# Attention logits as three rounded 64-row products in place of one fp32 product, with new instruction orders

## The chip, the cores and the metric

One Trainium2 chip, all 8 cores, one program on each. The batch of 32 is cut into 4 batches for each core; nothing is exchanged. The metric is the device time of the slowest core in microseconds (us). Engines: PE is TensorE, DVE VectorE, ACT ScalarE, POOL GpSimd, SP the engine that issues the DMAs.

## The reference

What is computed, for x and ctx of 32 x 64 x 512 (batch, channel, position), 8 heads of 64:

```
q = layernorm(x);  k = v = ctx
qh = softmax_over_head_channels(Wq @ q) * 64**-0.5
kh = softmax_over_positions(Wk @ ctx);  vh = Wv @ ctx
context = kh @ vh.T (per head);  out = Wo @ (context.T @ qh) + bo
x1 = x + out / max(norm(out), 1e-12) * g * 8
W_eff = U*relu(S*alpha+beta) @ Vh (top 64) + U_tail*S_tail @ Vh_tail + rank-4 term
y = x1 + layernorm(x1) @ W_eff.T + bias
```

The inputs and the output are fp32. (The kernel's layernorm before the last product is folded: W_eff has its row means taken out, and 1/std is applied at the end.)

## The kernel before

Two batches of 64 channels fill the 128 partitions; a core has two such pairs (p = 0, 1). A pair has four key tiles (128 rows of Wk each) and four query chunks (128 positions each), so there are 8 key units and 8 query units u, each with two halves b = 0, 1, one per batch of the pair: 16 key softmaxes k and 16 query softmaxes v.

A key unit: `k_logit` (L421) multiplies, for each b, 64 rows of Wk (stationary, 64x128) with 64 rows of the context (moving, 64x512) into PSUM bank ps_kl[b]. Half b sits on partitions 64b to 64b+63 (`rows_of`), so the two products of a unit lie in different row halves of the array. DVE takes the row maximum (`k_maximum`), ACT the exponential with its sum (`k_exponent`), PE transposes the result in four pieces (`k_turn`) and ACT copies it to ekT (`k_copy`). A query unit: `q_logit` (L467) does the same with x_nrm as stationary and Wq as moving operand into ps_q[b]. DVE takes maxima by head, subtracts (`q_subtract`, from v = 4 on; for the first four, PE subtracts by a small product, `q_shift`), ACT exponentiates, DVE sums and inverts (`q_total`, `q_inverse`), POOL normalises (`q_norm`), PE transposes (`q_turn`), ACT copies (`q_copy`). Unit u's logits need the PSUM banks of the unit before: `k_logit(u)` waits for k_exponent up to 2u-1, `q_logit(u)` for the subtractions up to v = 2u-1.

`m_product` (ekT with ctxT), `g_product` and `o_all`/`o_part` make the attention output (ps_o), all as pairs of 64-column products. Beside them ACT, DVE and POOL prepare V and U of the feed-forward part: each is split into a rounded part (`V_hi`, fp32r) and the rest (`V_lo`), and `w_product` (L556) adds three products hi.hi + lo.hi + hi.lo in the rounded format. The tail (`square_sum`, `norm_rows`, `o_normal`, `residual`, `x1_turn`, `ffn_all`, `ffn_half`, `y_sum`) is the norm, the residual, the feed-forward product (again three rounded ones) and the output.

Each engine runs a fixed list of steps in the order of a table (TENSOR_ORDER, SCALAR_ORDER, VECTOR_ORDER, POOL_ORDER); semaphores link them. A step that waits holds up all behind it on its engine. SP issues all loads at the start in one fixed list: c_in (first pair), wk_sb in two parts (columns 0 to 127, then 128 to 511), x_pair, wq_sb, vo_sb, and so on. x_nrm is made by x_stats, x_moments, x_variance, x_centre (DVE), x_rstd (POOL) and x_normal (ACT, L638).

Of the kernel before, what the change touches and what calls it, by code (L numbers as in the profile page):

```python
# [51 lines left out]
def ordered(steps):  # L52
# [11 lines left out]
    w_product4 w_product5 w_product6 w_product7 q_turn12 w_product8 w_product9 w_product10 q_turn13 w_product11
    w_product12 q_turn14 w_product13 x1_turn0 q_turn15 o_part1 o_part2 o_part3 square_sum1 square_sum2 w_product14
    w_product15 square_sum3 norm_rows1 norm_rows2 norm_rows3 ffn_all0 ffn_all1 x1_turn1 x1_turn2 x1_turn3 ffn_all2
    ffn_all3 ffn_half0 ffn_half1 ffn_half2 ffn_half3 ffn_half4 ffn_half5 ffn_half6 ffn_half7
""")
SCALAR_ORDER = ordered("""
    k_exponent0 k_exponent1 k_copy0 x_normal0 k_copy1 k_exponent2 k_exponent3 k_copy2 q_exponent0 q_exponent1  # L70
    k_copy3 k_exponent4 k_exponent5 k_copy4 q_exponent2 q_exponent3 q_copy0 k_exponent6 k_copy5 k_exponent7 k_copy6
    q_copy1 v_sum0 k_copy7 q_exponent4 q_exponent5 k_exponent8 q_copy2 k_exponent9 v_centre0 k_copy8 q_copy3
    x_normal1 q_exponent6 q_exponent7 k_copy9 q_copy4 k_exponent10 k_exponent11 v_sum1 q_copy5 k_copy10 q_exponent8
    q_exponent9 m_copy0 q_copy6 k_copy11 k_exponent12 k_exponent13 q_copy7 k_copy12 v_sum2 rank_sum0 q_copy8
    k_exponent14 k_exponent15 k_copy13 q_exponent10 u_high0 k_copy14 q_exponent11 v_centre1 k_copy15 q_copy9 v_high0
    v_high1 o_square0 u_high1 u_high2 v_sum3 rank_right0 q_exponent12 m_copy1 q_copy10 v_centre2 v_centre3 v_high2
    u_high3 v_high3 o_bias0 q_exponent13 q_copy11 w_high0 q_exponent14 q_exponent15 q_copy12 q_copy13 q_copy14
    w_high2 x1_high0 q_copy15 o_bias1 o_square1 o_square2 o_bias2 o_bias3 o_square3 w_high3 x1_high1 x1_high2
    x1_high3
""")  # L80
VECTOR_ORDER = ordered("""
    k_maximum0 k_maximum1 x_stats0 x_moments0 x_variance0 x_centre0 k_maximum2 k_maximum3 vo_scale0 vo_scale1
    q_maximum0 q_maximum1 x_stats1 k_maximum4 x_moments1 k_maximum5 q_total0 singular0 q_total1 q_inverse0
    q_maximum2 q_maximum3 q_inverse1 k_maximum6 q_total2 k_maximum7 q_total3 q_inverse2 q_inverse3 q_maximum4
    q_maximum5 q_subtract4 q_subtract5 k_maximum8 k_maximum9 x_centre1 q_total4 x_variance1 q_inverse4 q_maximum6
# [942 lines left out]
```

## Time and profile before

| | us |
|---|---|
| median of 3 runs | 92.04 (91.21 to 92.37) |
| the profiled execution | 91.61 |
| its span, first to last instruction, slowest core | 90.1 (cores 88.5 to 90.1) |
| PE busy | 80.7 |
| DVE busy | 64.0 |
| ACT busy | 57.0 |
| POOL busy | 36.9 |

### The profile page before, as it was taken

What the parts mean: (1) busy time and instruction counts of PE and PEld (TensorE: products, weight loads), DVE (VectorE), ACT (ScalarE), POOL (GpSimd) and SP (SyncE); (2) the same over time, 40 slices, a digit from 0 to 9 for tenths busy, and PEclk for the clock granted to TensorE, in tenths of its full rate; (3) what the DMA queues carried; (4) which work ended last, traced back from release to release, by engine and by line L of the source; (5) the groups of instructions that cost most, each with busy time, mean ns of one, the idle gap of its engine ahead of it and who ended that gap; (6) DMA issues with size and microseconds to landing.
All of it is one profiled execution on the core that took longest, in us unless ns stands there. A gap on an engine that the chain in (4) does not pass through costs nothing.

```text
span 90.1 us, 1925 instructions; the slowest of 8 cores (88.5 to 90.1 us)
## 1 busy us (share of the span) xinstructions
PE 80.7 (90%) x513; PEld 50.2 (56%) x513; DVE 64.0 (71%) x143; ACT 57.0 (63%) x124; POOL 36.9 (41%) x46
## 2 busy tenths in 40 slices
...
DMA packets 2386, 5.66 MB, mean 63 GB/s; under 512 B 388, under 2 KB 900, under 8 KB 2120
## 3 DMA queue, kind: packets, MB, share of 16 engines
...
q14 instruction: 6, 0.05, 0.2%
HBM read 5.02 MB, written 0.52 MB: 62 GB/s over the span
## 4 chain that ended last, share of the span: by engine, by line
PE 72%; DMA 8%; issue 5%; DVE 3%; ACT 3%; POOL 2%; SPq 1%; DVEq 1%; POOLq 1%; ACTq 0%
PE ps_kl L571 13%; PE ps_q L480 10%; DMA x_pair<-first 8%; PE ps_qt L495 8%; PE ps_m L452 8%; PE ps_kt L438 7%; PE ps_kl L429 7%; PE ps_o L501 5%; PE ps_m L463 2%; PE ps_m L501 2%; PE ps_kl L579 2%; ACT eq L664 2%; PE ps_kt L533 1%; PE ps_kl L574 1%; DVE st L917 1%
## 5 line engine op out<-in xcount | busy, mean ns | idle before, releaser
L354 POOL TENSOR_TENSOR qn<-eq,rec_q 128x512 f32<-128x512 f32 x16 | 16.6, 1042 | 30.1 <-DVE rec_q L805 29.5
L769 DVE TENSOR_REDUCE neg_max_k<-ps_kl 128x1 f32<-128x512 f32 x16 | 10.4, 682 | 6.0 <-PE ps_kl L429 6.0
L647 ACT ACTIVATE ek<-ps_kl,neg_max_k 128x512 f32<-128x512 f32 x16 | 11.0, 702 | 5.0 <-DVE neg_max_k L769 5.0
L672 ACT ACTIVATE qT<-ps_qt 128x512 f32<-128x512 f32 x16 | 9.6, 600 | 5.2 <-PE ps_qt L495 5.2
L801 DVE TENSOR_REDUCE sum_q<-eq 128x8 f32<-128x512 f32 x16 | 10.6, 677 | 2.1 <-ACT eq L667 1.6
L438 PEld LDWEIGHTS ps_kt<-ident,ek 128*128 128x128 f32 x64 | 7.0, 140 | 7.9 <-issue 7.6
L438 PE MATMUL ps_kt<-ident,ek 128*128 128x128 f32 x64 | 10.0, 279 | 1.0 <-ACT ek L647 0.7
L653 ACT ACTIVATE ekT<-ps_kt 128x512 f32<-128x512 f32 x16 | 9.6, 602 | 1.3 <-PE ps_kt L438 1.2
L480 PE MATMUL ps_q<-wq_sb,x_nrm 64*128 64x512 f32 x32 | 9.0, 638 | 1.4 <-ACT eq L664 0.9
L429 PE MATMUL ps_kl<-c_in,wk_sb 64*128 64x512 f32 x32 | 9.0, 638 | 1.1 <-DMA wk_sb<-first 0.8
L495 PE MATMUL ps_qt<-ident,qn 128*128 128x128 f32 x64 | 9.9, 278 | 0.0
L495 PEld LDWEIGHTS ps_qt<-ident,qn 128*128 128x128 f32 x64 | 7.3, 141 | 4.0 <-issue 3.4
L790 DVE TENSOR_TENSOR eq<-ps_q,neg_max_f 128x512 f32<-128x512 f32 x12 | 7.9, 684 | 1.0 <-POOL qn L354 0.8
L784 DVE TENSOR_REDUCE neg_max_f<-ps_q 128x8 f32<-128x512 f32 x12 | 7.8, 679 | 0.0
L667 ACT ACTIVATE eq<-eq 128x512 f32<-128x512 f32 x12 | 7.2, 632 | 0.9 <-DVE eq L790 0.9
L452 PE MATMUL ps_m<-ekT,ctxT 128*64 128x512 f32 x32 | 7.5, 598 | 0.0
L571 PE MATMUL ps_kl<-U_hi,V_hi 128*128 128x512 f32 x16 | 6.8, 423 | 0.2 <-POOL V_lo L360 0.2
L382 POOL TENSOR_TENSOR rnorm<-ssq_c,minus_half 128x2 f32<-128x2 f32 (+2 forms) x4 | 4.0, 1016 | 6.9 <-DVE ssq_c L893 6.9
L626 PE MATMUL ps_kt<-U_hi 128*128 128x512 f32 x12 | 4.8, 560 | 1.9 <-DVE U_hi L954 1.9
L571 PE MATMUL ps_kl<-U_lo,V_hi 128*128 128x512 f32 x16 | 6.3, 394 | 0.0
L571 PE MATMUL ps_kl<-U_hi,V_lo 128*128 128x512 f32 x16 | 6.3, 393 | 0.0
L360 POOL TENSOR_TENSOR V_lo<-v_sb,V_hi 128x512 fp32r<-128x512 f32 x4 | 5.5, 1398 | 0.0
...
## 6 DMA issues: line engine op xcount, KB each, us to landing
...
```

What stands on the lines that cost most here:

```text
L354: pool.tensor_tensor(qn[v % 2][:], eq[v % 3][:], rec_q[:, v, :].unsqueeze(2).to_broadcast([P, HEADS, DH]), ALU.mult).then_inc(q_norm, 1)
L429: last = pe.matmul(ps_kl[b][:], wk_sb[rows_of(b), at], c_in[rows_of(b), p, :], start=True, stop=True)
L438: last = pe.transpose(ps_kt[:, j * P:(j + 1) * P], ek[k % 4][:, j * P:(j + 1) * P], ident[:])
L452: last = pe.matmul(ps_m[b * C:(b + 1) * C, :], ctxT[:, 2 * p + b, j, :], ekT[2 * p + b][:, j, :], start=(j == 0), stop=(j == CHUNKS - 1))
L480: last = pe.matmul(ps_q[b][:], x_nrm[rows_of(b), p, at], wq_sb[rows_of(b), :], start=True, stop=True)
L495: last = pe.transpose(ps_qt[:, t * P:(t + 1) * P], qn[v % 2][:, 2 * t:2 * t + 2, :], ident[:])
L571: pe.matmul(ps[:], a[:, r, i * P:(i + 1) * P], b[:, r, :], start=(r == 0 and a is V_hi and b is U_hi), stop=False)
L647: act.activation(ek[k % 4][:], ps_kl[k % 2][:], ACT.Exp, bias=neg_max_k[:, k:k + 1], accum_out=sum_k[:, b // 2, t, b % 2:b % 2 + 1]).then_ ...
L653: act.activation(ekT[b][:, :, t * P:(t + 1) * P], ps_kt[:].rearrange("p (j n) -> p j n", j=CHUNKS), ACT.Copy).then_inc(k_sb[0], 1)
L672: act.activation(qT[b][:, :, j * P:(j + 1) * P], ps_qt[:].rearrange("p (t n) -> p t n", t=TILES), ACT.Copy).then_inc(q_sb[0], 1)
L769: dve.tensor_reduce(neg_max_k[:, k:k + 1], ps_kl[k % 2][:], AX.X, ALU.max, negate=True).then_inc(k_max, 1)
L801: dve.tensor_reduce(sum_q[:, v, :], eq[v % 3][:], AX.X, ALU.add).then_inc(q_sum, 1)
```

## The change

Context, x, Wk and Wq are each split: a rounded copy (type F32R, made by ACT) and the rest (rounded again, made by DVE; for the second context pair by POOL). A logit product becomes three rounds in the rounded format, each a pair of 64-row products, six instructions in place of two. x_nrm is gone; ACT writes x_hi in its place, and DVE computes x_lo. The new operand tiles take their room from tiles of the tail (o_sq, o_sb, o_nrm, x1, x1T_hi, x1T_lo share storage with them). All four order tables are new.

```
-                if u < 2:
-                    pe.wait_ge(wk_in[u], 16)
-                if t == 0:
-                    pe.wait_ge(c_landed[p], 16)
-                for b in range(2):
-                    last = pe.matmul(ps_kl[b][:], wk_sb[rows_of(b), at], c_in[rows_of(b), p, :], start=True, stop=True)
+                for w, c in ((WkT_hi, c_hi), (WkT_lo, c_hi), (WkT_hi, c_lo)):
+                    if u < 2 and c is c_hi:
+                        pe.wait_ge(wk_hi_ok if w is WkT_hi else wk_lo_ok, u + 1)
+                    if t == 0 and w is WkT_hi:
+                        pe.wait_ge((c_hi_ok if c is c_hi else c_lo_ok)[p], 1)
+                    for b in range(2):
+                        last = pe.matmul(ps_kl[b][:], w[rows_of(b), at], c[rows_of(b), p, :],
+                                         start=(w is WkT_hi and c is c_hi), stop=(c is c_lo))
...
-                    pe.wait_ge(wq_in, 16)
+                    pe.wait_ge(wq_lo_ok, 1)
                 if j == 0:
-                    pe.wait_ge(x_nrm_ok, p + 1)
+                    pe.wait_ge(x_lo_ok, p + 1)
...
-                for b in range(2):
-                    last = pe.matmul(ps_q[b][:], x_nrm[rows_of(b), p, at], wq_sb[rows_of(b), :], start=True, stop=True)
+                for x, w in ((x_hi, WqT_hi), (x_lo, WqT_hi), (x_hi, WqT_lo)):
+                    for b in range(2):
+                        last = pe.matmul(ps_q[b][:], x[rows_of(b), p, at], w[rows_of(b), :],
+                                         start=(x is x_hi and w is WqT_hi), stop=(w is WqT_lo))
...
+            def wk_high(i):
+                act.wait_ge(wk_in[i], 16)
+                cols = WK_PARTS[i]
+                act.activation(WkT_hi[:, cols], wk_sb[:, cols], ACT.Copy).then_inc(wk_hi_ok, 1)
+            def wq_high(_):
+                act.wait_ge(wq_in, 16)
+                act.activation(WqT_hi[:], wq_sb[:], ACT.Copy).then_inc(wq_hi_ok, 1)
+            def c_high(p):
+                act.wait_ge(c_landed[p], 16)
+                act.activation(c_hi[:, p, :], c_in[:, p, :], ACT.Copy).then_inc(c_hi_ok[p], 1)
...
+            def c_low(p):
+                dve.wait_ge(c_hi_ok[p], 1)
+                dve.tensor_tensor(c_lo[:, p, :], c_in[:, p, :], c_hi[:, p, :], ALU.subtract).then_inc(c_lo_ok[p], 1)
+            def wk_low(i):
+                dve.wait_ge(wk_hi_ok, i + 1)
+                cols = WK_PARTS[i]
+                dve.tensor_tensor(WkT_lo[:, cols], wk_sb[:, cols], WkT_hi[:, cols], ALU.subtract).then_inc(wk_lo_ok, 1)
+            def wq_low(_):
+                dve.wait_ge(wq_hi_ok, 1)
+                dve.tensor_tensor(WqT_lo[:], wq_sb[:], WqT_hi[:], ALU.subtract).then_inc(wq_lo_ok, 1)
...
+            def x_low(p):
+                dve.wait_ge(x_hi_ok, p + 1)
+                dve.scalar_tensor_tensor(out=x_lo[:, p, :], in0=x_cen[:, p, :], scalar=rstd1[:, p:p + 1], in1=x_hi[:, p, :],
+                                         op0=ALU.mult, op1=ALU.subtract).then_inc(x_lo_ok, 1)
```

Of the tables, one line of TENSOR_ORDER before and now:

```
-    rank_left0 q_turn10 q_logit7 g_product1 norm_rows0 q_turn11 w_product0 w_product1 w_product2 w_product3
+    square_sum0 q_turn9 w_product0 w_product1 w_product2 q_logit7 g_product1 norm_rows0 q_turn10 w_product3
```

The start of ACT's list before: the first exponentials (ek) come first of all.

```order
L730 ACTIVATE scratch<-U_hi 128x1
L647 ACTIVATE ek,sum_k<-ps_kl,neg_max_k 128x512 x2
L653 ACTIVATE ekT<-ps_kt 128x4x128
L641 ACTIVATE x_nrm<-x_cen,rstd 128x512
L653 ACTIVATE ekT<-ps_kt 128x4x128
```

The same place now:

```order
L762 ACTIVATE scratch<-U_hi 128x1
L668 ACTIVATE c_hi<-c_in 128x512
L660 ACTIVATE WkT_hi<-wk_sb 128x128
L660 ACTIVATE WkT_hi<-wk_sb 128x384
L679 ACTIVATE ek,sum_k<-ps_kl,neg_max_k 128x512 x2
L685 ACTIVATE ekT<-ps_kt 128x4x128
L664 ACTIVATE WqT_hi<-wq_sb 128x512
L673 ACTIVATE x_hi<-x_cen,rstd 128x512
```

Three rounded copies stand ahead of the first exponential, the third of them on the second part of wk_sb, and a fourth ahead of x_hi.

PE around the last query logits (unit 7) before; ps_q<-wq_sb,x_nrm are the logits, ps_m<-ekT,ctxT is m_product, ps_kl<-U,V are w_product:

```order
L452 MATMUL ps_m<-ekT,ctxT 64x512 x8
L533 MATMUL ps_kt<-batch_of,o_sq 128x2 x4
L609 MATMUL ps_kl<-Bm_r,R_r 68x512
L495 MATMUL ps_qt<-ident,qn 128x128 x4
L480 MATMUL ps_q<-wq_sb,x_nrm 128x512 x2
L463 MATMUL ps_m<-VO,M_sb 64x128 x8
L543 MATMUL ps_kt<-ident,rnorm 64x128 x8
L495 MATMUL ps_qt<-ident,qn 128x128 x4
```

And now, from the third product of V and U on:

```order
L590 MATMUL ps_kl<-U_hi,V_hi 128x512
L590 MATMUL ps_kl<-U_hi,V_lo 128x512
L590 MATMUL ps_kl<-U_lo,V_hi 128x512
L498 MATMUL ps_q<-WqT_hi,x_hi 128x512 x2
L498 MATMUL ps_q<-WqT_hi,x_lo 128x512 x2
L498 MATMUL ps_q<-WqT_lo,x_hi 128x512 x2
L480 MATMUL ps_m<-VO,M_sb 64x128 x8
L562 MATMUL ps_kt<-ident,rnorm 64x128 x8
L514 MATMUL ps_qt<-ident,qn 128x128 x4
```

Nine products of the feed-forward weights (w_product0 to 2, of which the last three are shown) now stand ahead of the last query logits; one q_turn that stood ahead of them now stands behind.

DVE where it subtracts the maxima for v = 12 and 13 (eq0 and eq1 from ps_q0 and ps_q1), on which the last query logits wait, before:

```order
L784 TENSOR_REDUCE neg_max_f0<-ps_q0 128x8
L784 TENSOR_REDUCE neg_max_f1<-ps_q1 128x8
L790 TENSOR_TENSOR eq0<-ps_q0,neg_max_f0 128x512
L790 TENSOR_TENSOR eq1<-ps_q1,neg_max_f1 128x512
L840 SCALAR_TENSOR_TENSOR U_lo<-u_sb,cols_sb,U_hi 128x512 x3
```

And now:

```order
L935 CAST rb_r<-ps_kl0 68x512
L927 SCALAR_TENSOR_TENSOR vr_r<-r4_sb,vr_mean,vr_r 4x512
L834 TENSOR_REDUCE neg_max_f0<-ps_q0 128x8
L938 TENSOR_TENSOR rb_r<-ps_kl0,rb_r 4x512
L890 SCALAR_TENSOR_TENSOR U_lo<-u_sb,cols_sb,U_hi 128x512 x2
L943 TENSOR_SCALAR ssq_c<-ps_kt 128x8
L871 TENSOR_SCALAR g8<-cols_sb 128x1
L834 TENSOR_REDUCE neg_max_f1<-ps_q1 128x8
L840 TENSOR_TENSOR eq0<-ps_q0,neg_max_f0 128x512
L859 RECIPROCAL rec_k<-sum_k 128x8
L840 TENSOR_TENSOR eq1<-ps_q1,neg_max_f1 128x512
```

The U_lo, vr_r and rb_r steps that stood behind the second subtraction now stand ahead of it.

## Rows read from the trace of the kernel before

**Rows 1.** Windows of core 1: four stretches of the span, busy time by engine

```profile
core 1: us, PE busy (x) PEld busy (x) DVE busy (x) ACT busy (x) POOL busy (x), PEclk, DMA share, GB/s
0.00:22.58 22.58, 17.35 (x100) 9.66 (x101) 13.37 (x29) 11.43 (x25) 4.79 (x14) 1.00 0.80 223
22.58:55.90 33.32, 33.17 (x191) 16.29 (x191) 30.69 (x67) 31.97 (x72) 12.37 (x13) 1.00 0.01 2
55.90:86.80 30.90, 30.20 (x225) 24.28 (x224) 19.11 (x47) 13.62 (x28) 19.77 (x20) 1.00 0.02 5
86.80:90.10 3.30, 0.00 (x0) 0.00 (x0) 0.88 (x2) 0.00 (x0) 0.00 (x0) 1.00 0.35 124
```

**Rows 2.** The page's chain that ended last, shares of the span by engine

```profile
PE 72%; DMA 8%; issue 5%; DVE 3%; ACT 3%; POOL 2%; SPq 1%; DVEq 1%; POOLq 1%; ACTq 0%
```

**Rows 3.** Groups of PE instructions: key logits, m_product, w_product; busy us, mean ns

```profile
L429 PE MATMUL ps_kl<-c_in,wk_sb 64*128 64x512 f32 x32 | 9.0, 638 | 1.1 <-DMA wk_sb<-first 0.8 <-issue 0.2
...
L452 PE MATMUL ps_m<-ekT,ctxT 128*64 128x512 f32 x32 | 7.5, 598 | 0.0
...
L571 PE MATMUL ps_kl<-U_hi,V_lo 128*128 128x512 f32 x16 | 6.3, 393 | 0.0
```

**Rows 4.** Timeline of one key unit on PE; start us, us, records; PEld is the weight load

```profile
37.07 1.13 PE L429 MATMUL ps_kl<-c_in,wk_sb 64*128 64x512 f32 x4
37.60 0.59 PE L429 MATMUL ps_kl<-c_in,wk_sb 64*128 64x512 f32 x2
37.17 0.19 PEld L429 LDWEIGHTS ps_kl<-c_in,wk_sb 64*128 64x128 f32 x2
38.12 0.42 PEld L495 LDWEIGHTS ps_qt<-ident,qn 128*128 128x128 f32 x4 [0.76 <-issue]
38.13 0.66 PE L495 MATMUL ps_qt<-ident,qn 128*128 128x128 f32 x4
```

**Rows 5.** Timeline: two rounded full-array products of w_product in a row

```profile
59.58 0.39 PE L571 MATMUL ps_kl<-U_hi,V_lo 128*128 128x512 f32 x1
59.81 0.40 PE L571 MATMUL ps_kl<-U_lo,V_hi 128*128 128x512 f32 x1
```

**Rows 6.** The start: Wk's loads, first exponential, query units 0 and 2, second pair of maxima

```profile
wk_sb<-first SPq DMA_DIRECT2D x1, 192.0 KB, 7.3
...
1.50 0.89 SPq L321 DMA_DIRECT2D wk_sb<-first  x2
8.33 0.69 ACT L647 ACTIVATE ek<-ps_kl,neg_max_k 128x512 f32<-128x512 f32 x1 [5.03 <-DVE neg_max_k L769]
13.19 1.13 PE L480 MATMUL ps_q<-wq_sb,x_nrm 64*128 64x512 f32 x4 [0.50 <-ACT x_nrm L641]
19.19 1.29 DVE L784 TENSOR_REDUCE neg_max_q<-ps_q 128x8 fp32r<-128x512 f32 x2
22.58 1.13 PE L480 MATMUL ps_q<-wq_sb,x_nrm 64*128 64x512 f32 x4 [0.24 <-ACT eq L664]
```

**Rows 7.** DVE from q_maximum2 to q_subtract13: window, longest wait, U_lo, VO; then q_logit7

```profile
19.19:53.37 34.18, 30.77 (x67) 1.00 0.05 21
DVE sum_q L801 <- ACT eq L667: 1.6, 2, 1.0
53.28 2.07 DVE L840 SCALAR_TENSOR_TENSOR U_lo<-u_sb,cols_sb,U_hi 128x512 fp32r<-128x512 f32 x3
L763 DVE TENSOR_SCALAR VO<-ps_o 64x256 f32<-64x256 f32 x2 | 0.8, 422 | 0.1
55.89 0.70 PE L480 MATMUL ps_q<-wq_sb,x_nrm 64*128 64x512 f32 x2
```

**Rows 8.** Rounded copy on ACT and rest on POOL, as made for V

```profile
L687 ACT ACTIVATE V_hi<-v_sb 128x512 fp32r<-128x512 f32 x4 | 2.4, 625 | 0.0
L360 POOL TENSOR_TENSOR V_lo<-v_sb,V_hi 128x512 fp32r<-128x512 f32 x4 | 5.5, 1398 | 0.0
```

More of the change, by code:

```diff
@@ L63 @@
-    rank_left0 q_turn10 q_logit7 g_product1 norm_rows0 q_turn11 w_product0 w_product1 w_product2 w_product3
[L64 to L67, printed above, removed]
+    k_turn3 q_logit1 k_turn4 k_logit3 q_shift2 q_shift3 q_turn0 k_turn5 q_logit2 k_turn6 q_turn1 k_logit4 k_turn7
@@ L72 @@
[L72 to L76, printed above, removed]
@@ L80 @@
+    q_copy12 x1_high0 q_copy13 o_square1 o_bias1 w_high2 q_copy14 w_high3 q_copy15 o_bias2 o_square2 o_square3
+    o_bias3 x1_high1 x1_high2 x1_high3
 """)
 VECTOR_ORDER = ordered("""
[L82 to L84 removed]
@@ L95 @@
-    x1_moments1 x1_low2 x1_low3 x1_variance1 y_sum0 y_sum1 y_sum2
+    wk_low0 c_low0 k_maximum0 k_maximum1 wk_low1 x_stats0 x_moments0 x_variance0 x_centre0 k_maximum2 wq_low0 x_low0
+    k_maximum3 vo_scale0 q_maximum0 q_maximum1 x_stats1 k_maximum4 k_maximum5 q_total0 q_total1 q_inverse0
+    q_maximum2 q_maximum3 x_moments1 q_inverse1 k_maximum6 k_maximum7 q_total2 q_total3 rank_scale0 q_inverse2
+    q_inverse3 q_maximum4 x_variance1 q_maximum5 q_subtract4 q_subtract5 vo_scale1 k_maximum8 k_maximum9 x_centre1
@@ L193, in xattn_ffn @@
         c_in = sb("c_in", [P, PAIRS, N])
-        x_nrm = sb("x_nrm", [P, PAIRS, N])
+        c_hi = sb("c_hi", [P, PAIRS, N], F32R)
+        c_lo = sb("c_lo", [P, PAIRS, N], F32R)
+        x_hi = sb("x_hi", [P, PAIRS, N], F32R)
+        x_lo = sb("x_lo", [P, PAIRS, N], F32R)
         ctxT = sb("ctxT", [P, BATCH, CHUNKS, C])
```

86 lines of the change are left out of this document (51 added, 35 removed).

## The prediction

> **What bounds the kernel now.** I read the windows first. From 22.58 us, where the third query unit's logits start, to 86.80 us PE is busy 33.17 of 33.32 us and 30.20 of 30.90 us [rows 1]; the chain that ended last is 72% PE [rows 2]. So PE's work counts one for one from 22.58 us on. But the second window also shows ACT at 31.97 and DVE at 30.69 of the same 33.32 us: three engines are near their limit there, and a PE that gets faster by over 4% meets ACT, one that gets faster by 8% meets DVE. Before 22.58 us PE is busy 17.35 of 22.58 us, and the start is a chain through loads, DVE and ACT. The clock is full in every window (granted 1.00), the level of 2.4 GHz.
>
> **The saving in a logit unit.** A unit takes PE 1.06 us: it starts at 37.07 and the transpose behind it at 38.13 [rows 4]. Inside, the two row halves start together, in two waves of two records, at 37.07 and 37.60, 0.53 apart; the four weight loads are done by 37.36, the second two (at 37.17) beside running products, so only the first wave waits for weights, about 0.10. A wave lasts 0.43: m_product's pairs of the same length keep 7.5 us over 16 pairs, 0.47 with their entries [rows 3]. The next step's weights load only at 38.12, after 0.76 us idle, which is the exit: 38.13 less 37.60 less 0.43, 0.10. So 0.10 + 2 x 0.43 + 0.10 = 1.06.
>
> A rounded full-array product of the same 512 columns follows the one before it after 59.81 - 59.58 = 0.23 us [rows 5]. The trace shows no rounded product of 64 rows. Three waves at that spacing give 0.10 + 0.69 + 0.10 = 0.88 us, 0.18 less than 1.06. Bounds: at half a plain wave each (0.215) a unit is 0.84, 0.22 less; if the halves don't run beside each other, six products of 0.23 make it 1.58, 0.52 more. I take 0.88, as both halves did start together in the fp32 waves, and the row for the spacing has the new type and length. Ten units from 22.58 us on: 10 x 0.18 = 1.8 us (2.2 at the low bound).
>
> Leaving and entering a mode is paid in these 0.10s. The order now changes between full-array, row-half and column-half steps 48 times, before 45 (counted in the two tables): at 0.10 to 0.15 each, +0.3 to 0.45, take 0.3. The Trainium skill, TensorEngine Tiling (Array Packing), Key Properties, says that a change of tiling mode, not of tile, drains TensorE, which speaks against the change; the idle loader and the late weights at 38.12 [rows 4] agree, and the sum has it already in the 0.10s.
>
> **What is added elsewhere.** ACT makes four new copies (Wk in two parts, Wq, context of two pairs: five instructions) of up to 0.63 [rows 8], about 2.5 us, of which only one of 0.5 lies behind 13 us. x_hi replaces x_nrm at the same price. POOL gets one rest of 1.40 [rows 8] ahead of q_norm2, in a stretch where it is busy 12.37 of 33.32 us [rows 1]: hidden. No DMA moves.
>
> **The start.** ACT's third copy stands ahead of all exponentials and waits for the second part of Wk. Its issue begins at about 1.97 (the second half of 1.50 + 0.89) and lands 7.3 later, at 9.3 [rows 6]. The copy of 384 columns takes some 0.5, so the first exponential starts at about 9.8 instead of 8.33. Behind it: k_logit1, then on DVE k_maximum2, Wq's rest and x_lo (0.7 each), and q_logit0 at about 14.4 instead of 13.19, +1.2. Up to query unit 2 this shrinks: the four units between give back 4 x 0.18 = 0.7, and VO's second scaling (two of 0.42 [rows 7]) has left this stretch of DVE. I put q_logit2 at 22.85, +0.3, and DVE's q_maximum2 at 20.2, +1.0 against 19.19 [rows 6]. At best both are even with before; at worst +1.2 stays.
>
> **DVE's queue in the middle.** q_logit7 waits for q_subtract13. Before, DVE ran from q_maximum2 at 19.19 to the end of q_subtract13 at 53.37, 34.18 us with 30.77 busy [rows 7], and q_logit7 started at 55.89, 2.5 us later: DVE had slack. Now seven full-width steps more stand ahead of q_subtract13 (x_lo of pair 1, three U_lo, vr_r's rest, the two rb_r steps) at 2.07/3 = 0.69 [rows 7], 4.8 us; VO 0.84; five small ones 0.4; one q_total and q_inverse less, -0.8: +5.3. Without any idle DVE ends q_subtract13 at 20.2 + 30.8 + 5.3 = 56.3. PE alone would be at q_logit7 at 55.9 + 0.3 (start) - 9 x 0.18 + 2.07 (nine products of 0.23 moved ahead) - 0.44 (q_turn10 behind) + 0.1 (mode) = 56.3. The two are level, and DVE decides by its idle time, of which it had 34.18 - 30.77 = 3.4 before, 1.6 of it waiting for ACT's exponentials with nothing else at hand [rows 7]. Most of that was free, as PE did not wait. Bounds 0 and 3.4; I take 0.7, nearer the low end, since the added steps depend on nothing of the softmax and stand where the waits were. What queues behind q_logit7 on PE is g_product1 and all the rest. q_logit7 then starts at 57.0.
>
> **From q_logit7 to the end.** Before 30.9 us to 86.80 with 0.7 idle. Now less one unit 0.18, less 2.07, plus 0.44, plus 0.2 for modes: 29.3. I leave 0.1 more for waits in the tail: with the products of V and U now all ahead of q_turn15, only the feed-forward products fill PE while the last norm is made. PE ends at 86.4, 0.4 earlier. The 3.3 us behind it stay [rows 1].
>
> **Sum.** Against the profiled execution's own 91.61 (span 90.1, 1.5 around it): -0.4 gives 91.2. The three runs have a median of 92.04 and a low of 91.21, so that execution is a usual one; a change of 2%, 1.8 us, is about what a measurement of this kernel can tell from none.
>
> **Rivals.** A: PE's gain comes through whole. The DVE waits vanish, the start is even, waves are 0.215: q_logit7 starts at 56.3 - 0.3 - 9 x 0.04 = 55.6, the end comes at 85.0, 1.8 earlier: 89.8; if the start's four units show as well (0.4), 89.4. For it: orders can place filler under each wait. Against: ACT at 31.97 and DVE at 30.69 of 33.32 [rows 1], and 5.3 us more work for DVE before q_logit7. Chance 0.22, of 2% or more.
>
> B, the slower side: DVE keeps its idle of 3.4 between q_maximum2 and q_subtract13. Then q_logit7 starts at 59.7, PE stands for 3.4 us in all at the query logits, and the end is 2.3 later: 93.9. It decides from 1.1 us of idle on (loss) and from 2.9 us (over 2%). For it: sums and inverses wait for ACT by construction, and ACT is just as full. Chance 0.12.
>
> C: the rounded halves do not overlap, 1.58 a unit. PE reaches q_logit7 at 56.3 + 9 x 0.70 = 62.6 and ends 5.9 later than before: 97.5. Against: the fp32 halves start together [rows 4]. Chance 0.04. The milder form, weights waited for in each wave (0.10 more for two of three), gives 1.09 a unit, no saving: q_logit7 at 58.2, the end at 87.8, 1.0 later, 92.6; chance 0.05. A page puts packing below its full factor: the Trainium skill, TensorE: Matmul & The Clock Gate, Part 3, Measured speedup, gives 3.07 for four row tiles of 512 columns. By that share (0.77) a wave would be 0.28 and a unit 1.04, an estimate from that page, and the time that of this milder form; the fp32 waves at 0.43 for two halves [rows 4] show no such loss.
>
> **How the numbers follow.** The likeliest, 91.2 with its own range of 89.9 to 92.8 (idle of 0 to 2 us on DVE, the start by 0.3 either way), has 0.57; A 0.22; B 0.12; C 0.04 and its milder form 0.05. A is the faster side, B, C and a small part of the milder form and of the likeliest the slower: faster 0.22, same 0.60, slower 0.18. The range takes the low end from A (89.5) and reaches upwards to B's (93.8).
>
> **What would show it.** Right: logit records of one wave starting together, a unit at 0.84 to 0.90; first exponential near 9.8, q_logit0 near 14.4, q_logit2 near 22.9; q_subtract13 ending at 56 to 58 with q_logit7 right behind it, and PE waits on DVE's subtractions that before did not exist. Wrong: a unit over 1.0 (saving), DVE idle over 2 us ahead of q_subtract13 (B), q_logit7 bound by nothing but PE (A), or a last exponential or q_turn that waits for V's and U's steps on ACT or POOL, whose order I only summed.

## The result, and the profile after

The changed kernel takes 95.09 us (median of four runs, 95.0 to 97.32); the kernel before took 92.0 beside it (91.21 to 92.37). Two further executions on record took 94.01 and 95.31. The ratio is 1.033, with a 95% interval of 1.024 to 1.042: slower, and the time lies outside the forecast range of 89.5 to 93.8. On a second chip it was 95.93 against 91.99, ratio 1.032 (1.027 to 1.038). The ratios leave disturbed runs out, so they can differ from the ratio of two medians (there 1.043, 3.9 us, in place of some 3.0). The profiled execution took 97.32 us, since on core 0 the clock fell and its span is 95.7; the other seven spans are 90.7 to 93.1, where before all eight were 88.5 to 90.1. So I read core 1 (91.5) for the usual course, core 7 (90.7) for the best, and core 0 for what ended last.

Windows of core 1 after, cut where [rows 1] are cut by meaning: to the third query unit, to q_logit7, and from there to 87.90, shortly before PE's last product ends at 88.7.

```profile
core 1: us, PE busy (x) PEld busy (x) DVE busy (x) ACT busy (x) POOL busy (x), PEclk, DMA share, GB/s
0.00:22.62 22.62, 16.96 (x112) 11.00 (x113) 15.56 (x32) 14.53 (x32) 6.01 (x15) 1.00 0.76 222
22.62:60.08 37.46, 34.08 (x212) 19.33 (x213) 36.83 (x72) 34.69 (x76) 17.79 (x16) 1.00 0.01 2
60.08:87.90 27.82, 27.82 (x216) 22.73 (x217) 18.07 (x45) 10.43 (x23) 14.76 (x17) 1.00 0.01 1
```

The middle is 37.46 us long in place of 33.32, PE stands idle in it for 3.4 us, and the engine that is full is DVE, 36.83 of 37.46. Nine of V's and U's products have been moved from the tail ahead of q_logit7, which gives back a part: q_logit7 to PE's last product is 28.6 us in place of 30.9. The page's chain of the slowest core, to be read against [rows 2], has PE at half its former share:

```profile
PE 35%; DVE 17%; DMA 15%; issue 12%; SPq 7%; ACT 7%; DVEq 1%; POOL 1%; ACTq 0%; POOLq 0%
DMA v_sb<-v_t 15%; PE ps_kl L590 9%; DVE neg_max_f L834 4%; PE ps_qt L514 4%; PE ps_kl L598 3%; PE ps_q L598 3%; DVE sum_q L851 3%; PE ps_q L498 3%; DVE eq L840 3%; SPq L337 2%; DVE neg_max_k L819 2%; PE ps_m L520 2%; PE ps_kl L445 2%; ACT ek L679 1%; PE ps_kt L562 1%
```

The load of V, which was not on the chain before, has 15% of it. It enters on ACT, where the new order puts v_sum0, the first reader of V, ahead of q_exponent2 (before: behind q_copy1, at 25.92 us without a wait). The timelines of ACT on core 0 and core 7 after, v_sum0 alone:

```profile
22.75 0.63 ACT L710 ACTIVATE x1b<-v_sb 128x512 f32<-128x512 f32 x1 [2.86 <-DMA v_sb<-v_t]
...
20.00 0.63 ACT L710 ACTIVATE x1b<-v_sb 128x512 f32<-128x512 f32 x1 [0.28 <-DMA v_sb<-v_t]
```

The other cores wait 0 (core 6) to 2.23 us there. The starts of the query logits show who loses it (from each core's timeline of PE):

| | wait for V | q_logit0 | q_logit1 | q_logit2 | q_logit7 | span |
|---|---|---|---|---|---|---|
| before, core 7 | none | 12.64 | 17.15 | 21.85 | 55.15 | 89.4 |
| before, core 1 | none | 13.19 | 17.88 | 22.58 | 55.89 | 90.1 |
| after, core 7 | 0.28 | 12.95 | 17.14 | 21.83 | 59.27 | 90.7 |
| after, core 1 | 1.16 | 12.85 | 17.04 | 22.62 | 60.08 | 91.5 |
| after, core 3 | 2.23 | 13.13 | 17.31 | 23.97 | 61.52 | 93.1 |
| after, core 0 | 2.86 | 13.12 | 17.30 | 24.58 | 64.16 | 95.7 |

From q_logit1 to q_logit2 it is 4.5 us on core 6, which does not wait, 4.7 on core 7 and 7.3 with the longest wait, and on cores 7, 1 and 3 all that follows is level: 37.4 to 37.6 from q_logit2 to q_logit7. Core 0 lost 2.1 us more there. Its windows:

```profile
20.00:22.50 2.50, 1.59 (x12) 1.23 (x10) 1.37 (x3) 0.00 (x0) 2.26 (x2) 1.00 0.50 197
22.50:24.58 2.08, 0.00 (x0) 0.03 (x1) 0.52 (x1) 1.83 (x5) 0.00 (x0) 0.77 0.17 59
24.58:30.00 5.42, 5.42 (x22) 3.63 (x23) 4.54 (x13) 3.97 (x10) 2.59 (x3) 0.50 0.02 8
30.00:32.50 2.50, 2.50 (x18) 1.64 (x18) 2.02 (x4) 1.75 (x4) 0.00 (x0) 0.91 0.00 0
```

PE does nothing from 21.6 to 24.58 (2.99 us by its timeline), first while ACT waits for V, then for the exponentials behind v_sum0. Before that gap ends the granted clock falls, and behind it the clock (the column behind POOL) is 0.50, the level of 1.2 GHz, until past 30 us.

The logit unit itself did what it should. One query unit on PE, core 1, with its weight loads, as in [rows 4]:

```profile
36.09 0.50 PE L498 MATMUL ps_q<-WqT_hi,x_hi 64*128 64x512 f32 x2
36.43 0.40 PE L498 MATMUL ps_q<-WqT_hi,x_lo 64*128 64x512 f32 x2
36.66 0.40 PE L498 MATMUL ps_q<-WqT_lo,x_hi 64*128 64x512 f32 x2
36.99 0.66 PE L514 MATMUL ps_qt<-ident,qn 128*128 128x128 f32 x4
36.09 0.19 PEld L498 LDWEIGHTS ps_q<-WqT_hi,x_hi 64*128 64x128 f32 x2 [0.17 <-issue]
36.20 0.19 PEld L498 LDWEIGHTS ps_q<-WqT_hi,x_lo 64*128 64x128 f32 x2
```

The two halves of each wave start together, the second wave's weights load beside the first, and the unit takes 0.90 us in place of 1.06.

Last, DVE. From the start of q_maximum2 at 18.41 to the end of q_subtract13 at about 60.0 it is 41.61 us with 39.99 busy on core 1, before 34.18 with 30.77 [rows 7]. Groups of that stretch after, those that changed most (mean ns behind the comma):

```profile
L890 DVE SCALAR_TENSOR_TENSOR U_lo<-u_sb,cols_sb,U_hi 128x512 fp32r<-128x512 f32 x3 | 3.7, 1247 | 0.0
...
L927 DVE SCALAR_TENSOR_TENSOR vr_r<-r_sb,vr_mean,vr_r 4x512 fp32r<-4x512 f32 x1 | 1.3, 1335 | 0.0
...
L920 DVE SCALAR_TENSOR_TENSOR Bm_r<-r_sb,r_tmp,Bm_r 4x512 fp32r<-4x512 f32 x1 | 1.2, 1204 | 0.0
L900 DVE TENSOR_TENSOR r_tmp<-r_sb,r_tmp 68x1 f32<-68x1 f32 x1 | 1.0, 959 | 0.0
```

The same instructions took 742, 741, 740 and 142 ns before. And the timelines of DVE and POOL on core 1 where it is worst:

```profile
54.90 2.92 DVE L890 SCALAR_TENSOR_TENSOR U_lo<-u_sb,cols_sb,U_hi 128x512 fp32r<-128x512 f32 x2
54.29 1.27 POOL L375 TENSOR_TENSOR V_lo<-v_sb,V_hi 128x512 fp32r<-128x512 f32 x1
55.82 1.45 POOL L375 TENSOR_TENSOR V_lo<-v_sb,V_hi 128x512 fp32r<-128x512 f32 x1 [0.26 <-ACT V_hi L719]
```

Each of these long DVE steps reads two tiles in SBUF and lies beside a POOL step that does so too. (One that reads a single tile, the cast of R_r, also took 819 ns for 559.) DVE steps with one operand in PSUM beside the same POOL steps keep their 0.67. How r_tmp can take seven times as long is seen in the timelines of DVE and POOL of the same kernel on another chip, core 1 of after_again:

```profile
37.38 0.96 DVE L900 TENSOR_TENSOR r_tmp<-r_sb,r_tmp 68x1 f32<-68x1 f32 x1
37.27 1.05 POOL L369 TENSOR_TENSOR qn<-eq,rec_q 128x512 f32<-128x512 f32 x1
```

The small step ends when the POOL step beside it ends: it is not slowed in proportion, it waits.

### The profile page after: what moved, and what is told of

It reads as the page before. It is cut to its first block, busy times and chain, and to the rows that moved or that the text cites. A ratio compares the mean times of both kernels' runs of the same rounds, so it can differ in the third digit from the quotient of the medians.

```text
span 95.7 us, 2017 instructions; the slowest of 8 cores (90.7 to 95.7 us)
## 1 busy us (share of the span) xinstructions
PE 82.2 (86%) x545; PEld 55.7 (58%) x545; DVE 71.5 (75%) x149; ACT 59.7 (62%) x129; POOL 38.8 (40%) x47
## 4 chain that ended last, share of the span: by engine, by line
PE 35%; DVE 17%; DMA 15%; issue 12%; SPq 7%; ACT 7%; DVEq 1%; POOL 1%; ACTq 0%; POOLq 0%
DMA v_sb<-v_t 15%; PE ps_kl L590 9%; DVE neg_max_f L834 4%; PE ps_qt L514 4%; PE ps_kl L598 3%; PE ps_q L598 3%; DVE sum_q L851 3%; PE ps_q L498 3%; DVE eq L840 3%; SPq L337 2%; DVE neg_max_k L819 2%; PE ps_m L520 2%; PE ps_kl L445 2%; ACT ek L679 1%; PE ps_kt L562 1%
## 5 line engine op out<-in xcount | busy, mean ns | idle before, releaser
L369 POOL TENSOR_TENSOR qn<-eq,rec_q 128x512 f32<-128x512 f32 x16 | 17.1, 1072 | 34.0 <-DVE rec_q L855 32.5
L455 PE MATMUL ps_kt<-ident,ek 128*128 128x128 f32 x64 | 11.0, 299 | 1.0 <-ACT ek L679 1.0
L455 PEld LDWEIGHTS ps_kt<-ident,ek 128*128 128x128 f32 x64 | 7.5, 150 | 7.0 <-issue 7.0
L514 PEld LDWEIGHTS ps_qt<-ident,qn 128*128 128x128 f32 x64 | 8.0, 150 | 2.5 <-issue 2.0
L498 PE MATMUL ps_q<-WqT_hi,x_hi 64*128 64x512 f32 x16 | 4.3, 524 | 5.4 <-ACT eq L696 3.6
L498 PEld LDWEIGHTS ps_q<-WqT_hi,x_hi 64*128 64x128 f32 x16 | 1.7, 196 | 7.2 <-issue 7.2
## 6 DMA issues: line engine op xcount, KB each, us to landing
v_sb<-v_t SPq DMA_DIRECT2D x1, 1024.0 KB, 14.1
```

Source lines behind the costliest of these rows:

```text
L369: pool.tensor_tensor(qn[v % 2][:], eq[v % 3][:], rec_q[:, v, :].unsqueeze(2).to_broadcast([P, HEADS, DH]), ALU.mult).then_inc(q_norm, 1)
L455: last = pe.transpose(ps_kt[:, j * P:(j + 1) * P], ek[k % 4][:, j * P:(j + 1) * P], ident[:])
L498: last = pe.matmul(ps_q[b][:], x[rows_of(b), p, at], w[rows_of(b), :], start=(x is x_hi and w is WqT_hi), stop=(w is WqT_lo))
L514: last = pe.transpose(ps_qt[:, t * P:(t + 1) * P], qn[v % 2][:, 2 * t:2 * t + 2, :], ident[:])
```

## The experiments

Three theories stood at the start: V (ACT's wait for V's load), VectorE (its longer queue ahead of q_subtract13) and cost (the added steps cost the same wherever they stand). The clock came in with the first four runs. Each time is the median of four runs unless told, beside the kernel before on the same chip.

| run | us | before | ratio (95%) |
|---|---|---|---|
| e1_vsum_late | 97.02 | 92.34 | 1.048 (1.038 to 1.058) |
| e2_old_orders | 94.72 | 92.34 | none given |
| e3_plain_new_order | 97.00 | 92.34 | 1.050 (1.042 to 1.058) |
| e4_dve_relief | 96.19 | 92.34 | 1.035 (1.025 to 1.045) |
| after_again | 95.93 | 91.99 | 1.032 (1.027 to 1.038) |
| e5_v_low_memset (10 runs) | 93.43 | 91.99 | 1.013 (1.009 to 1.017) |
| e6_vsum_in_before | 94.60 | 91.99 | none given |
| e7_more_filler | 94.00 | 91.99 | 1.020 (1.016 to 1.025) |
| g1_products_only | 90.90 | 92.36 | 0.982 (0.979 to 0.986) |
| e9_filler_alone | 95.26 | 92.36 | 1.020 (1.014 to 1.027) |
| f2_x_low_sooner | 96.35 | 92.36 | 1.043 (1.039 to 1.046) |
| f1_second_pair | 96.03 | 92.36 | 1.041 (1.037 to 1.044) |
| e8_old_orders_filler | 93.03 | 91.97 | 1.015 (1.009 to 1.022) |
| f1b_x_low_back | 92.86 | 91.97 | 1.016 (1.006 to 1.025) |
| f3_pool_splits (10 runs) | 92.61 | 91.97 | 1.006 (1.001 to 1.011) |
| h1_less_filler | 94.70 | 91.97 | 1.028 (1.018 to 1.038) |

**V's wait alone.**

```diff
-    k_copy4 v_sum0 q_exponent2 q_exponent3 k_exponent6 k_copy5 q_copy0 k_exponent7 k_copy6 q_copy1 rank_sum0
+    k_copy4 q_exponent2 q_exponent3 k_exponent6 k_copy5 q_copy0 k_exponent7 k_copy6 q_copy1 v_sum0 rank_sum0
```

> v_sum0, the first step that needs V's load, goes back behind q_copy1 on ScalarE, where the kernel before has it; nothing else moves. Theory V (in the changed kernel ScalarE stands 0.3 to 2.9 us in front of v_sum0, before q_exponent2, so q_logit2 comes late and nothing gives it back): q_logit2 starts at about 21.8 on every core, the cores end level at 90.7 to 91.2, the slowest core loses 1.5 to 2.4 us and the kernel takes 92.8 to 93.6. Rival, VectorE theory alone (the start is absorbed, since every core waits for VectorE's q_subtract13 later anyway): 94.5 to 95.2, q_logit7 at 60 as before. Rival, cost theory (the added steps cost what they cost wherever they stand): 95.

q_logit1 to q_logit2 is 4.5 us on all eight cores: theory V holds for that stretch. But the time was 97.02, far over the 92.8 to 93.6 of theory V and over its rivals too. The profile shows what took the place of the wait, on cores 0, 2 and 7: the granted clock fell in the start. Windows of core 0:

```profile
10.00:12.50 2.50, 2.19 (x42) 1.49 (x38) 2.21 (x6) 1.04 (x3) 0.70 (x1) 1.00 1.04 376
12.50:15.00 2.50, 0.96 (x7) 0.60 (x7) 2.28 (x5) 2.10 (x5) 0.00 (x0) 1.00 1.06 294
15.00:18.00 3.00, 3.00 (x12) 1.92 (x12) 2.44 (x5) 1.48 (x4) 0.00 (x0) 0.50 1.02 245
```

PE stood 1.6 us for x_lo ahead of q_logit0, and 3.4 us at half clock follow. On cores 2 and 7 PE stood 1.2 and 1.1 us for Wk's rounded copy ahead of k_logit0, and some 6.8 us at half clock follow from 8 us on. The changed kernel was not run on that chip, so the 97.02 can't be set beside its 95.09.

The mirror image, the kernel before with v_sum0 put ahead of q_exponent2 and nothing else:

```diff
-    k_exponent5 k_copy4 q_exponent2 q_exponent3
+    k_exponent5 k_copy4 v_sum0 q_exponent2 q_exponent3
```

> The kernel before, with nothing changed but v_sum0 moved on ScalarE from behind q_copy1 to ahead of q_exponent2, where the changed kernel has it. Theory V: ScalarE stands in front of v_sum0 for 0.5 to 3 us, core by core, q_logit2 starts 9.4 us after q_logit0 on no core but the luckiest and up to 12 on others, the slowest core is later by 1 to 2.5 us and now and then also by a fall of its clock: 93.5 to 95.5. Rival (the wait is absorbed, since the stretches behind it have slack): 91.5 to 92.5.

94.60 (92.78 to 95.28). ACT waited 0.5 to 1.9 us for V on seven cores, and q_logit0 to q_logit2 is 9.2 to 11.0 us. In the profiled execution, 92.78 and the lowest, no core's clock fell, and q_logit1 to q_logit2 took up to 6.3 us in place of 4.7; that is theory V's wait alone. The other three took 2.2 to 3.3 us more than before, two of them with a lower mean clock on single cores (0.982), so how much of that is the wait is not known. No interval could be given. Theory V stands, for 0.8 us and more.

**The clock.** Filler are products whose result nobody reads; they keep PE running in the start, 8 ahead of k_logit0 and 4 ahead of k_turn0 (WARM_UPS). Three runs: the changed kernel again, e1 with more filler, and the changed kernel with the filler alone:

```diff
-WARM_UPS = 8, 4
+WARM_UPS = 12, 7, 3
...
-    vo_product0 q_logit0
+    vo_product0 warm_up2 q_logit0
```

> The changed kernel itself, once more, on the same chip as the three others of this call. In its first profile the stretch from q_logit0 to q_logit7 was 46.3 us on the one core whose ScalarE hardly waited for V's load and up to 51.0 on the one whose clock fell, and q_logit7 to the end of the span 31.4. All theories: 94.5 to 97; what it must show is whether the cores that end last are again those with a V wait of over 1 us or a stretch at 0.50 of the clock.

> e1_vsum_late with more of the filler products with which TensorE bridges the start: 12 in place of 8 ahead of k_logit0, 7 in place of 4 ahead of k_turn0, and 3 new ones ahead of q_logit0, which waits there for x_lo. Clock theory (e1_vsum_late was slow because TensorE stood 1.1 to 1.8 us in the start on single cores, after which their granted clock was 0.50 for 3.4 or 6.8 us): no core falls before 20 us, the cores end within 2.5 us of each other and the kernel takes 92.8 to 94.3. Rival (the spread of the cores comes from when their loads land, and the clock adds nothing that they would not wait for anyway): 95.5 to 97 as in e1_vsum_late, or 0.3 to 0.8 more than it from the filler itself.

> The changed kernel with the filler of e7_more_filler (12, 7, 3), v_sum0 left where the change has it. Theory of two causes (the changed kernel's 1.9 us over e7_more_filler are partly falls of the clock in the start and partly ScalarE's wait for V's load): no fall before 20 us, the cores that end last are those with the longest wait ahead of q_exponent2, 94.4 to 95.2. Rival, the clock alone: 94.0, as e7_more_filler. Rival, the wait for V alone: 95.5 to 96, as the changed kernel.

The changed kernel's last core was core 0 again, with half clock from 9 to 20 us (q_logit0 at 16.13, not 13), then core 3, with the wait for V. With filler no core falls before 20 us, in e7 the eight spans lie between 91.4 and 92.4, and its four runs between 93.92 and 94.02. So V and the clock together are 1.9 us of the 3.9 by the medians, 1.1 of some 3.0 by the ratios (1.032 and 1.020). How they share it is less sure. Cores that waited 1.9 to 2.2 us for V and whose clock did not fall (core 3 of the changed kernel on both chips, core 5 of e9) end at 93.1 to 93.2, against at most 92.4 in e7: the wait alone leaves 0.7 to 0.8 us there. The filler alone gave the same ratio as filler and v_sum0 together, 1.020, but its runs scatter from 93.83 to 96.09, and in its profile the last cores are 6 and 5, with q_logit2 at 23.87 and 24.34 in place of 22.3 to 23.4, and core 6's clock at 0.50 from 25 to 28 us, behind the wait. A gap that V's wait makes can thus also cost the clock.

The kernel before shows the same price when a gap is made in it:

```diff
-WARM_UPS = 8, 4
+WARM_UPS = 8, 1
```

> The kernel before with one filler product in place of four ahead of k_turn0, so that TensorE stands 1.1 to 2 us for the first exponential; no other change. Clock theory: the granted clock is 0.50 for a stretch that begins by 12 us on most cores, which end 2 us later or more each: 94 to 96.5. Rival (a gap of TensorE costs nothing where it would wait anyway): 91.8 to 92.5.

94.70, inside the 94 to 96.5 of the clock theory. I expected falls on most cores; in the profile two of eight fell (0 and 2) and a third, core 7, ran its products at the slow rate all through the start. Timeline of PE on core 7, where the four records of a logit unit take 2.08 us and later 1.13:

```profile
10.33 1.08 PE L438 MATMUL ps_kt<-ident,ek 128*128 128x128 f32 x4 [1.10 <-ACT ek L647]
11.34 2.08 PE L429 MATMUL ps_kl<-c_in,wk_sb 64*128 64x512 f32 x4
13.35 1.11 PE L438 MATMUL ps_kt<-ident,ek 128*128 128x128 f32 x4
...
22.40 1.13 PE L480 MATMUL ps_q<-wq_sb,x_nrm 64*128 64x512 f32 x4 [0.67 <-ACT eq L664]
```

The granted clock is recorded as 1.00 there all the same, as a window of that core shows:

```profile
13.00:19.00 6.00, 6.00 (x48) 3.37 (x46) 3.84 (x8) 1.94 (x5) 0.00 (x0) 1.00 1.04 285
```

Cores 0 and 7 ended last, at 94.1 and 94.7, the others at 88.9 to 92.0.

**VectorE's queue.**

```diff
-    rank_split1 u_low1 u_low2 ssq_clamp0 gain0 q_maximum13 q_subtract12 k_inverse1 q_subtract13
+    rank_split1 ssq_clamp0 gain0 q_maximum13 q_subtract12 k_inverse1 q_subtract13 u_low1 u_low2
...
-    w_product0 w_product1 w_product2 q_logit7 g_product1 norm_rows0 q_turn10
+    w_product0 q_logit7 g_product1 norm_rows0 q_turn10 w_product1 w_product2
```

> e1_vsum_late, and with it u_low1 and u_low2 (2.0 to 2.9 us on VectorE) go behind q_subtract13, and w_product1 and w_product2, which read them, behind norm_rows0. VectorE theory (q_logit7 waits for VectorE's queue to q_subtract13, not for TensorE): q_logit7 starts at 57 to 58 in place of 60, 1.0 to 2.0 us less than e1_vsum_late, 91.2 to 92.3. Rival (the time is only moved: w_product1 and 2 and what follows wait for the same steps later): within 0.4 us of e1_vsum_late.

q_logit7 came earlier as expected, 44.7 us behind q_logit0 on core 0 in place of 46.3, but q_logit7 to the end took 32.9 on core 1 in place of 31.4: the sum is 77.6 against 77.7. On cores whose clock did not fall the rival was right, this only moves the time. The 96.19 is 0.8 less than e1 and fits neither theory: falls of the clock, which differ from run to run, lie over both. On all eight cores PE now stands some 1.3 us ahead of q_logit7; on cores 0 and 2 a stretch of 3.4 us at half clock follows, on the others none.

Next, GpSimd's part in VectorE's long steps:

```diff
-                pool.tensor_tensor(V_lo[:, r, :], v_sb[:, r, :], V_hi[:, r, :], ALU.subtract).then_inc(v_lo_ok[r], 1)
+                pool.memset(V_lo[:, r, :].bitcast(F32), 0.0).then_inc(v_lo_ok[r], 1)
```

> The changed kernel with GpSimd's four V_lo steps made memsets, which read nothing from SBUF; V's rest is zero, so that its part of the products is left out. Theory of sharing (VectorE's steps that read two tiles in SBUF stretch while GpSimd reads two tiles itself): U_lo x4 falls from a mean of 1225 ns to 700 to 900, vr_r's rest from 1327 and Bm_r's from 1200 to about 750, VectorE ends q_subtract13 1.5 to 2.5 us sooner and q_logit2 to q_logit7 takes 35 to 36 us in place of 37.4. Rival (the steps are long for a reason of their own, such as their tiles): their means stay above 1100 and the stretch at 37.4.

Groups of DVE, core 1:

```profile
L890 DVE SCALAR_TENSOR_TENSOR U_lo<-u_sb,cols_sb,U_hi 128x512 fp32r<-128x512 f32 x4 | 2.9, 746 | 0.0
...
L927 DVE SCALAR_TENSOR_TENSOR vr_r<-r_sb,vr_mean,vr_r 4x512 fp32r<-4x512 f32 x1 | 1.3, 1314 | 0.0
```

U_lo is back at 746 ns, the stretch from q_logit2 to q_logit7 is 35.9 us in place of 37.4, and the kernel takes 93.43, 2.5 less than the changed one beside it (1.8 by the ratios). vr_r's and Bm_r's rests stay long, which I had wrong: they lie beside qn steps, which this run keeps. The stretch is 1.5 us shorter, which is three U_lo at 0.5 each. On cores without wait or fall q_logit0 to the end is then 76.0 to 76.2 us, where before has 76.6 to 76.9 with its V_lo kept. The Trainium skill, GPSIMD Engine Reference, Key points, says that GpSimd shares its SBUF interfaces with VectorE and that they contend with VectorE's instructions "in a 2-port perf mode or with two SBUF inputs". The runs agree on the second case: 1,247 ns beside V_lo, 746 without.

**Products without their casts, and the reverse.**

```diff
-                for b in range(2):
-                    last = pe.matmul(ps_kl[b][:], wk_sb[rows_of(b), at], c_in[rows_of(b), p, :], start=True, stop=True)
+                for n in range(3):
+                    for b in range(2):
+                        last = pe.matmul(ps_kl[b][:], Z_r[rows_of(b), at], Z_r[rows_of(b), :], start=(n == 0), stop=(n == 2))
```

> The kernel before in its own orders and with no cast or rest, but each logit as three rounded products, all three of one constant tile (so the logits are constants, and what they should be is left out; the waits for the loads and steps of before stay). This is TensorE's saving without the steps that it costs. Theory of the sum (16 units times about 0.17 is 2.7 us of TensorE, of which the part is worth its size in which TensorE bounds, 22.6 us and later): q_logit0 to q_logit7 is 41.0 to 41.8 in place of 42.5, the kernel takes 90.3 to 91.6. Rival (VectorE and ScalarE set the pace as soon as TensorE is quicker): the stretch stays at 42.3 to 42.5, 91.7 to 92.2.

90.90, a ratio of 0.982, and q_logit0 to q_logit7 41.0 us: the saving on PE is real and worth 1.5 us of the kernel (1.6 by the ratio).

```diff
-                        last = pe.matmul(ps_kl[b][:], w[rows_of(b), at], c[rows_of(b), p, :],
-                                         start=(w is WkT_hi and c is c_hi), stop=(c is c_lo))
+                for b in range(2):
+                    last = pe.matmul(ps_kl[b][:], WkT_hi[rows_of(b), at].bitcast(F32), c_hi[rows_of(b), p, :].bitcast(F32),
+                                     start=True, stop=True)
```

> The new orders and all casts and rests with their waits stay, but each logit is one plain fp32 product of the rounded parts again, so the rests are left out of the sum. This takes away TensorE's saving alone, about 0.17 us in each of 16 units or 2.7 us of TensorE. VectorE theory (TensorE stands idle for VectorE and ScalarE through most of the keys, so its saving is worth little): 95.0 to 96.0. Rival (TensorE bounds the changed kernel, and its saving is worth its full size): 97.3 to 98.

97.00, between the 95.0 to 96.0 of the theory and the 97.3 to 98 of its rival, and cores at 92.9 to 95.5 with a full clock. Part of that is a later start (q_logit0 at 14.1 to 16.6, where e1 on the same chip has 13.0 to 14.7 on cores without a fall ahead of it): the plain k_logit0 has to wait for both rests before it starts. q_logit0 to the end is 78.7 us on core 1 against 77.7 on the changed kernel's core 7: there the products are worth 1.0 us, less than in the old orders; plain products also keep PE busier in the start, and one run of four had a core with a mean clock under 0.98, of the changed kernel's four beside e7 two.

**The orders.** Rounded products and all their steps, in the orders of before; then with filler. On VectorE, for one:

```diff
-    u_low1 u_low2 ssq_clamp0 gain0 q_maximum13 q_subtract12 k_inverse1 q_subtract13
+    q_maximum12 q_maximum13 q_subtract12 q_subtract13 u_low0 u_low1 u_low2 ssq_clamp0
```

> The rounded products and every step that they need stay, but all four engines run in the orders of the kernel before, with the new steps put in at the nearest places (c_high1 behind k_copy2, x_low1 ahead of k_maximum10, c_low1 behind q_norm1). Theory V and VectorE theory together (the loss comes from what the new orders put ahead of q_exponent2 and q_subtract13): v_sum0 does not wait, u_low0 to u_low2 and rank_rest stand behind q_subtract13 again, q_logit7 starts at 55 to 57, the kernel takes 90.8 to 92.3. Cost theory (seven full-width steps of 0.69 and more lie on VectorE whatever the order): 94.5 to 95.5, with q_logit7 near 60.

> e2_old_orders (all logits rounded, orders of before with the new steps put in) with the filler 12, 7, 3 of e7_more_filler, and nothing else. Orders theory: q_logit0 to the end of the span 77.1 as in e2_old_orders against 77.8 in e7_more_filler, q_logit0 near 14.0 on all cores, no early fall: 93.0 to 93.6. Rival (the old orders only look better because their profile had few falls): 93.8 to 94.3.

e2 took 94.72 (93.85 to 95.56), not the 90.8 to 92.3 of the orders: the time is that of the cost theory, though q_logit7 starts at 55.9 to 57.6, as the orders theory had it, and not near 60. With filler, e8 took 93.03 against e7's 94.00: the new orders cost 1.0 us by the medians and 0.5 by the ratios, whose intervals overlap. The traces are clearer, q_logit0 to the end is 77.0 us in place of 77.8 (76.3 on one core). In the old orders these steps of DVE mostly stand beside no such step of POOL, groups of DVE on core 1:

```profile
L891 DVE SCALAR_TENSOR_TENSOR U_lo<-u_sb,cols_sb,U_hi 128x512 fp32r<-128x512 f32 x4 | 3.5, 917 | 0.0
L921 DVE SCALAR_TENSOR_TENSOR Bm_r<-r_sb,r_tmp,Bm_r 4x512 fp32r<-4x512 f32 x1 | 0.7, 741 | 0.0
L928 DVE SCALAR_TENSOR_TENSOR vr_r<-r_sb,vr_mean,vr_r 4x512 fp32r<-4x512 f32 x1 | 0.7, 741 | 0.0
```

What is left against before, 1.1 us (1.4 by the ratio), is mostly the start: q_logit0 at 13.6 to 14.4 where before has 11.9 to 13.2, and then 77.0 us against 76.7.

**Attempts at a version that beats both.** Rounded products in the second pair alone, and the place of x_low1 on VectorE, as f1b has it (-) and as f1 and f2 have it (+):

```diff
+                for x, w in ((x_hi, WqT_hi), (x_lo, WqT_hi), (x_hi, WqT_lo)) if p else ():
...
-    x_low1 k_maximum10
+    q_maximum7 x_low1
```

> Rounded products only for the logits of the second pair of batches (k_logit4 to 7, q_logit4 to 7); those of the first pair are plain fp32 products as before, so that nothing is cast ahead of the first exponentials and x_low0, c_low0 are gone; Wk's and Wq's rests and c_low1 run on GpSimd where it stands idle (10 to 18 us), in the orders of before. Sum: q_logit0 at 11.9 to 13.2 as before, eight units of 0.17 us are 1.4 us less TensorE in the stretch that it bounds, VectorE has one step more (x_low1, 0.69): 90.5 to 91.5, faster than before by 0.5 to 1.5. Rival (VectorE's steps stretch beside GpSimd's rests in the start, or ScalarE's three added casts delay the exponentials): 91.8 to 93.

> e2_old_orders (all three logit parts rounded, in the orders of before) with the filler 12, 7, 3, and x_low1 moved on VectorE up behind q_maximum7, since TensorE waited 0.7 for it ahead of q_logit4. Orders theory (a part of the loss is what the new orders put ahead of q_subtract13; with the old ones q_logit0 to the end is 77.1 and not 77.8): q_logit0 to q_logit7 41.4 to 42.0, the end 76.4 to 76.9 behind q_logit0, no core falls early, 92.7 to 93.5. Rival (orders are worth nothing): 94.0, as e7_more_filler.

> f1_second_pair with x_low1 on VectorE put back ahead of k_maximum10. Theory of the blocked queue (f1_second_pair was slow because x_low1 stood 2.3 us in VectorE's queue for ScalarE's x_hi, ahead of q_subtract6 and 7, and TensorE idled and its clock fell at 36 us): the fall at 36 is gone, q_logit4 waits under 1 us, 91.7 to 92.8. Rival (rounded products in half of the units lose in any case): 93 or more.

```diff
+            def split_(name, src, hi, lo, ready, count):
+                pool.wait_ge(ready, count)
+                pool.tensor_copy(hi, src).then_inc(split[name], 1)
+                pool.wait_ge(split[name], 1)
+                pool.tensor_tensor(lo, src, hi, ALU.subtract).then_inc(split[name], 1)
```

> The orders of before and all its steps on ScalarE and VectorE, nothing added there. Seven units are rounded products (k_logit4 to 7, q_logit5 to 7); the roundings and rests of Wk, Wq, the second contexts and the second x are made by GpSimd alone, between 10 and 20 us and behind q_norm5, where it stands idle. Theory (the change loses by where its casts and rests run, not by the products): 7 of the 16 units of g1_products_only, q_logit2 to q_logit7 32.3 to 32.8 in place of 33.3, 91.3 to 92.0 beside 92.2 for before on average. Rival (GpSimd's splits stretch VectorE's steps or come late for q_norm0 or k_logit4): 92.5 to 94.

None did. f1 (and f2_x_low_sooner, which had the same fault) made a stall of my own, the waits of f1's core 0:

```profile
DVE x_lo L824 <- ACT x_hi L694: 2.3, 1, 2.3
PE ps_q L520 <- DVE eq L861: 2.3, 1, 2.3
```

PE then idles, and five of eight cores are at 0.50 for 3.4 us from 36 us on. With x_low1 put back, f1b has no such fall and takes 92.86. f3, whose splits run on GpSimd, with nothing added to ScalarE or VectorE, takes 92.61: q_logit2 to q_logit7 is 33.0 in place of 33.3, 0.3 better and not the 0.5 to 1.0 expected, and the tail is 0.4 longer, with PE waiting 0.6 for POOL's V_lo (0.2 before). So what PE saved was given back at V_lo. Why the median is still 0.6 above before is not shown: the profiled execution, 91.53, was the fastest of the ten.

## Why the prediction was wrong

Three steps failed: the order of ACT's list, which was put at nothing; the clock, taken to stay full; and the term for DVE's added work, which was mis-sized. The last one alone was about enough: e7, without V's wait and without a fall before 20 us, still takes 94.00, just outside the range, and 1.1 of its 2.0 us over before lie behind q_logit0 (77.8 us to the end in place of 76.7).

- **The unit**, 1.06 to 0.88: measured 0.90. Halves together, weights hidden: right. With it rival C and its milder form fell.
- **The start**, q_logit0 at 14.4: wrong in the profiled execution, 12.6 to 14.1 by core, as the rounded copy of Wk's second part began at 5.9 on core 1, where I had its load land at 9.3; the first exponential started at 7.7 to 9.3, not 9.8, and q_maximum2 at 18.4 and 18.5 on cores 1 and 7, not 20.2. On later chips q_logit0 came nearer to it (up to 14.7 where no fall is recorded). q_logit2 at 22.85: 21.8 to 24.6.
- **The order on ACT, which I "only summed"**: the first step that failed. I counted what was added to ACT and not what was moved there. v_sum0 waits for a 1 MB load, and ahead of q_exponent2 it stops the whole softmax: 0 to 2.7 us by core. The last sentence named a doubt close to it (a last exponential behind V's steps); it had neither a price nor a chance.
- **The clock, full in every window**: the second. I read it as a property of the kernel; it held because filler closed PE's gaps. The added copies and rests reopen them (1.1 to 1.6 us ahead of k_logit0 and q_logit0), and a core then has 3.4 or 6.8 us at half clock, which is 1.7 or 3.4 us of work at full clock. With this and the one above the kernel is 1.9 us slower than e7_more_filler (1.1 by the ratios).
- **DVE's queue, +5.3 us busy and 0.7 idle**: the idle was near (0.7 on core 7, 1.6 on core 1), and that DVE decides was right, against rival B and its 3.4 of idle. The term was mis-sized: +9.2 busy (39.99 less 30.77). Of the 3.9 too little, three U_lo are 1.7 (1,247 for 690 ns), vr_r's rest 0.65, r_tmp 0.8, Bm_r's 0.5, and two smaller ones, R_r and s_tmp, 0.7; that is 4.3, so the rest of my sum was 0.4 too high. On core 1 q_subtract13 ends 3.0 us later than I had it: 1.8 earlier a start, 3.9 more busy, 0.9 more idle. q_logit7 at 59.3 to 60.1 on cores 7 and 1 is near rival B's 59.7, but that is luck of B's: it had idle time, and it was work. I took [rows 7]'s U_lo, made beside little work of POOL, for the price of all; [rows 8] show POOL's V_lo at 1,398, and I did not ask who stood beside it. The trace of before had the answer, in its fourth U_lo, core 1, beside V_lo (57.27 to 61.53 on POOL):

```profile
59.30 1.07 DVE L840 SCALAR_TENSOR_TENSOR U_lo<-u_sb,cols_sb,U_hi 128x512 fp32r<-128x512 f32 x1
```

- **q_logit7 to PE's end**, 29.4: measured 28.6. I had kept the 0.7 us of idle of before; PE now has none (28.61 busy of 28.62).

By steps, in time against before, by medians from runs on three chips, by the ratios in brackets: products alone -1.5 (-1.6); with their casts and rests in the old orders and filler +1.1 (+1.4); in the new orders +2.0 (+1.9); without the added filler and with v_sum0 early +3.9 (+3.0).
